# Attention logit as a plain sum and a relu-weighted sum, with selectors made on ScalarE

## What was changed

The logit becomes the plain sum of z plus the sum of max(z, 0) times `a2_bend`; the tables are rescaled to match. ScalarE takes the plain sums straight from PSUM; VectorE takes the relu sums straight from PSUM, two steps at a time on the half that ScalarE isn't reading, and weighs the messages directly behind them. The selectors move to ScalarE as relu(1 - |dst - i|) in two passes. The one-hots are made for eight steps at once from row loads of eight steps. The order of VectorE's operations within a group is new.

```diff
+            done(dve.tensor_scalar(fold[:, :], C.a2_row[:, :], 0.0, -0.8, ALU.is_ge, ALU.mult))
+            done(dve.tensor_scalar(C.a2_bend[:, :], fold[:, :], -6.0, -0.8, ALU.mult, ALU.add))
+            done(dve.tensor_scalar(fold[:, :], fold[:, :], 1.0, None, ALU.add))
+            done(dve.tensor_tensor(C.a2_row[:, :], C.a2_row[:, :], fold[:, :], ALU.mult))
...
-                    for g in range(GPB):
-                        waits(sp, hot_ready, k * GPB + (g - 1))
+                    for h in range(2):
+                        waits(sp, hot_ready, k * 2 + (h - 1))
...
ScalarE:
-                def sum_bent(at, g):
-                    for j in range(GROUP):
-                        n = g * GROUP + j
-                        total = act.activation(bent[:, j, :], bent[:, j, :], ACT.Copy,
-                                               accum_out=bent_sum[:, at, n:n + 1])
-                    total.then_inc(bent_summed, 1)
+                def selectors(at, g):
+                    waits(act, pair_summed, (k - 2) * (BATCH // 2) + (g - 1) % GPB * (GROUP // 2))
+                    for j in range(GROUP):
+                        n = g * GROUP + j
+                        far = act.activation(sel[:, g % 2, j, :], C.iota_free[:, :], ACT.Abs, scale=-1.0,
+                                             bias=dstc[:, at, n:n + 1])
+                    far.then_inc(away_ready, 1)
+                def sharpen(g, groups):
+                    act.wait_ge(away_ready, groups)
+                    act.activation(sel[:, g % 2, :, :], sel[:, g % 2, :, :], ACT.Relu, scale=-1.0,
+                                   bias=C.ones[:, 0:1]).then_inc(sel_ready, 1)
                 for g in range(GPB):
...
                     if norm and g == 3:
                         act.wait_ge(norm_step, k * NS + (10 - NS))
                         act.activation(prob[:, :], diff[:, :], ACT.Exp).then_inc(prob_ready, 1)
                     if logits:
                         act.wait_ge(z_ready, k * GPB + (g + 1))
-                        act.activation(bent[:, :, :], z_ps[g % 2][:, :, 0:D], ACT.Abs).then_inc(bare_ready, 1)
+                        waits(act, straight_summed, k * GPB + (g - 1))
                         for j in range(GROUP):
+                            if j == GROUP // 2:
+                                act.wait_ge(high_bent, k * GPB + (g + 1))
                             n = g * GROUP + j
+                            total = act.activation(unread[:, 0, g % 2, j, :], z_ps[g % 2][:, j, 0:D], ACT.Copy,
                                                    accum_out=straight_sum[:, par, n:n + 1])
+                            if j == GROUP // 2 - 1:
+                                total.then_inc(low_summed, 1)
                         total.then_inc(straight_summed, 1)
+                    if sums and g < GPB - 1:
+                        selectors(par, g + 1)
+                        sharpen(g + 1, (k - 2) * GPB + (g + 2))
...
VectorE:
+            def one_hots(k, h, packs):
+                if packs[0] == 0:
+                    dve.wait_ge(rows_in[h], k * 16 + 16)
+                    waits(dve, z_ready, k * GPB + (2 * h - 2))
+                for pack in packs:
+                    hots = dve.tensor_scalar(hot[:, h, pack, :, :], row_sb[:, h, :, pack // 3, :],
+                                             C.iota_part[:, pack % 3:pack % 3 + 1], None, ALU.is_equal)
...
+                def bend(g, js):
+                    for j in js:
+                        n = g * GROUP + j
+                        total = dve.scalar_tensor_tensor(out=unread[:, 1, g % 2, j, :], in0=z_ps[g % 2][:, j, 0:D],
+                                                         scalar=0.0, in1=C.a2_bend[:, :], op0=ALU.max,
+                                                         op1=ALU.mult, accum_out=bent_sum[:, par, n:n + 1])
+                    return total
...
+                for g in range(GPB):
+                    h = g // 2
...
+                    if logits and g % 2 == 1:
+                        one_hots(k + h, 1 - h, (3,))
+                    if logits:
+                        dve.wait_ge(z_ready, k * GPB + (g + 1))
+                        waits(dve, bent_summed, k * GPB + (g - 1))
+                        bend(g, (2, 3)).then_inc(high_bent, 1)
+                    if norm and g == 1:
+                        done(3)
+                        dve.tensor_tensor(top[:, :], before[:, :], after[:, :], ALU.max).then_inc(norm_step, 1)
+                    if norm and g == 3:
+                        done(8)
+                        dve.tensor_tensor(delta[:, :], carried_c[:, :], top[:, 0:1], ALU.subtract
                                           ).then_inc(norm_step, 1)
+                        dve.tensor_tensor(diff[:, :], logit[:, :], top[:, :], ALU.subtract).then_inc(norm_step, 1)
+                    if logits and g % 2 == 0:
+                        one_hots(k + h, 1 - h, (0,))
+                    if logits:
+                        dve.wait_ge(low_summed, k * GPB + (g + 1))
+                        bend(g, (0, 1)).then_inc(bent_summed, 1)
+                    if norm and g == 3:
+                        done(9)
+                        dve.tensor_scalar(diag[:, :], C.ident[0:BATCH, 0:BATCH], delta[:, 0:1], None, ALU.mult
+                                          ).then_inc(norm_step, 1)
+                    if logits:
+                        weigh(g)
                     if sums:
...
+                        add_step(g, 0, place)
```

More of the change, by code:

```diff
@@ L44 @@
 GPB = BATCH // GROUP
+HALF = BATCH // 2
 SPLITS = 3
@@ L538, in relation_tables @@
         b = K.sb("b", [P, D])
-        signs = K.sb("signs", [P, D])
+        fold = K.sb("fold", [P, D])
         tab = K.sb("tab", [P, 2, D])
@@ L602, in _ @@
                                    b[:, :].unsqueeze(1).to_broadcast([P, 2, D]), ALU.add))
+            done(dve.tensor_scalar(fold[:, :], C.a2_row[:, :], 0.0, -0.8, ALU.is_ge, ALU.mult))
+            done(dve.tensor_scalar(C.a2_bend[:, :], fold[:, :], -6.0, -0.8, ALU.mult, ALU.add))
+            done(dve.tensor_scalar(fold[:, :], fold[:, :], 1.0, None, ALU.add))
+            done(dve.tensor_tensor(C.a2_row[:, :], C.a2_row[:, :], fold[:, :], ALU.mult))
             done(dve.tensor_tensor(tab[:, :, :], tab[:, :, :],
                                    C.a2_row[:, :].unsqueeze(1).to_broadcast([P, 2, D]), ALU.mult))
-            done(dve.tensor_scalar(signs[:, :], C.a2_row[:, :], 0.0, 0.8, ALU.is_ge, ALU.mult))
-            done(dve.tensor_scalar(C.a2_sign[:, :], signs[:, :], -0.4, None, ALU.add))
             split3(dve, scratch[:, :, :], tab[:, :, :], *(parts[:, 1, :, s, :] for s in range(3)), done)
@@ L811, in attention @@
         dstc = K.sb("dstc", [P, 2, BATCH])
-        row_sb = K.sb("row_sb", [P, 2, GROUP, 2, P], BF16)
+        row_sb = K.sb("row_sb", [P, 2, HALF, 2, P], BF16)
         got = K.sb("got", [P, GPB, GROUP, 2, D])
-        hot = K.sb("hot", [P, 2, 4, GROUP, P], BF16)
-        bent = K.sb("bent", [P, GROUP, D])
-        unread = K.sb("unread", [P, 2, GROUP, D], BF16)
+        hot = K.sb("hot", [P, 2, 4, HALF, P], BF16)
+        unread = K.sb("unread", [P, 2, 2, GROUP, D], BF16)
         straight_sum = K.sb("straight_sum", [P, 2, BATCH])
@@ L850, in attention @@
         straight_summed = K.sem("straight_summed")
-        bare_ready = K.sem("bare_ready")
-        bent_ready = K.sem("bent_ready")
+        low_summed = K.sem("low_summed")
+        high_bent = K.sem("high_bent")
+        away_ready = K.sem("away_ready")
         bent_summed = K.sem("bent_summed")
@@ L896, in emit @@
                 if logits:
-                    for g in range(GPB):
-                        waits(sp, hot_ready, k * GPB + (g - 1))
-                        sp.dma_start(row_sb[:, g % 2, :, :, :].rearrange("p s f e -> p (s f e)"),
-                                     over_partitions(C.row_tab[bass.ds(k * BATCH + g * GROUP, GROUP), :]
+                    for h in range(2):
+                        waits(sp, hot_ready, k * 2 + (h - 1))
+                        sp.dma_start(row_sb[:, h, :, :, :].rearrange("p s f e -> p (s f e)"),
+                                     over_partitions(C.row_tab[bass.ds(k * BATCH + h * HALF, HALF), :]
                                                      .rearrange("(a s) w -> a (s w)", a=1))
-                                     ).then_inc(rows_in[g % 2], 16)
-                        if norm and g == 1:
+                                     ).then_inc(rows_in[h], 16)
+                        if norm and h == 0:
                             sums_tables(k, 1 - par)
                 elif par == 0:
-                    sp.wait_ge(hot_ready, NBATCH * GPB - 1)
+                    sp.wait_ge(hot_ready, NBATCH * 2 - 1)
                     sp.dma_start(row_sb[:, 0, :, :, :].rearrange("p s f e -> p (s f e)"),
-                                 over_partitions(C.row_tab[0:GROUP, :].rearrange("(a s) w -> a (s w)", a=1))
```

(129 more changed lines are left out.)

## What the kernel has to compute

```python
for l in range(2):
    xj = x[src]; xi = x[dst]
    attn_in = concatenate([xj, rf, xi], axis=-1)          # rf = rel_emb[edge_type]
    h = leaky_relu(attn_in @ A1_w[l] + A1_b[l], 0.2)
    e = h @ A2_w[l] + A2_b[l]                              # the logit of an edge
    alpha = segment_softmax(e, dst, n)
    gate = sigmoid(edge_conf * G_w[l] + G_b[l])
    msg = (alpha * gate)[:, None] * ((xj @ Wv_w[l] + Wv_b[l]) * rf)
    x = relu(segment_sum(msg, dst, n) + x @ W0_w[l] + W0_b[l])
```

## Baseline

| what | value |
|---|---|
| median of 3 runs | 7776.18 us (7775.69 to 7778.29) |
| the profiled execution's own time | 7760.55 us |
| its span | 7758.8 us |
| TensorE (PE) busy | 5989.5 us, 77% |
| GpSimd (POOL) busy | 5249.4 us, 68% |
| VectorE (DVE) busy | 5288.3 us, 68% |
| ScalarE (ACT) busy | 3704.1 us, 48% |

### Profiler output for the unedited kernel

One profiled execution on the slowest core, in us unless ns is written; L12 is line 12 of the kernel. 1 busy time (PEld: TensorE's weight loads), 2 busy tenths in 40 slices (PEclk: granted clock), 3 DMA queues, 4 the chain that ended last, 5 costly groups with the idle time before them and its releaser, 6 DMA issues. The chain is left out here.

```text
span 7758.8 us, 194351 instructions
## 1 busy us (share of the span) xinstructions
PE 5989.5 (77%) x46725; PEld 4980.0 (64%) x46725; DVE 5288.3 (68%) x15840; ACT 3704.1 (48%) x19399; POOL 5249.4 (68%) x5032
## 2 busy tenths in 40 slices
PE   1589999999999958999999999994255555555554
PEld 0278888888888836888888888883233333333332
DVE  3878888888888878888888888886533333333334
ACT  0367777777777735777777777773000000000002
POOL 0077777777777705777777777772477777777771
PEclk9999999999999979999999999996555555555556
DMA  5344444444454434444445445443311111111113
GB/s 125 102 140 143 142 144 144 142 144 143 140 145 142 142 109 146 143 142 144 143 143 144 142 141 143 143 141 112 98 53 53 53 53 53 53 53 53 53 53 108
DMA packets 709910, 894.58 MB, mean 115 GB/s; under 512 B 326063, under 2 KB 454999, under 8 KB 709847
## 3 DMA queue, kind: packets, MB, share of 16 engines
q0 software_dynamic: 214032, 548.99, 24.4%
q1 hardware_dynamic: 495815, 344.88, 16.0%
HBM read 824.24 MB, written 68.91 MB: 115 GB/s over the span
## 5 line engine op out<-in xcount | busy, mean ns | idle before, releaser
L927 POOL DMA_INDIRECT a_got<-source_tab,a_index x3328 | 3653.3, 1098 | 1021.5 <-issue 896.9
L964 PE MATMUL a_z_ps<-rel_tabs,a_hot 128*128 128x256 bf16 x16640 | 2370.5, 273 | 59.7 <-DVE a_hot L1068 40.0
L1330 PE MATMUL s_sum_ps<-s_got,s_sel 128*128 128x129 f32 x3328 | 1149.2, 478 | 1116.0 <-DVE s_sel L1346 910.2
L1312 POOL DMA_INDIRECT s_got<-h_tab,s_index x1664 | 1577.7, 948 | 509.4 <-issue 497.6
L1330 PEld LDWEIGHTS s_sum_ps<-s_got,s_sel 128*128 128x128 f32 x3328 | 800.3, 317 | 1464.8 <-DVE acc L1356 706.1
L964 PEld LDWEIGHTS a_z_ps<-rel_tabs,a_hot 128*128 128x128 bf16 x16640 | 1458.6, 98 | 252.0 <-issue 69.0
L1356 DVE TENSOR_TENSOR acc<-acc,s_sum_ps 128x129 f32 x1664 | 482.4, 290 | 1324.5 <-PE s_sum_ps L1330 1174.1
L1068 DVE TENSOR_SCALAR a_hot<-a_row_sb,iota_part 128x512 bf16<-128x512 bf16 x3336 | 1171.5, 352 | 118.6 <-DMA a_row_sb<-row_tab 118.0
L973 PE MATMUL a_z_ps<-a_got,ident 128*128 128x128 f32 x6656 | 1054.0, 291 | 133.5 <-DMA a_got<-source_tab,a_index 124.7
L1014 ACT ACTIVATE a_msg<-a_msg,a_wgt 128x128 f32<-128x128 f32 x3328 | 1064.8, 403 | 155.3 <-DVE a_wgt L1138 155.3
L1100 DVE SCALAR_TENSOR_TENSOR acc<-acc,a_shrink,a_sum_ps 128x129 f32 x3328 | 1109.5, 333 | 9.1 <-DVE acc L1100 2.9
(11 more groups left out here) (194 smaller groups left out, 5215.2 us busy)
## 6 DMA issues: line engine op xcount, KB each, us to landing
a_row_sb<-row_tab SPq DMA_DIRECT2D x834, 256.0 KB
a_got<-source_tab,a_index POOLq DMA_INDIRECT x3328
s_got<-h_tab,s_index POOLq DMA_INDIRECT x1664, 2.5
source_tab<-n_out SPq DMA_DIRECT2D x196, 128.0 KB, 1.7
own_tab<-n_out SPq DMA_DIRECT2D x196, 64.0 KB, 1.5
m_own<-own_tab SPq DMA_DIRECT2D x28, 448.0 KB, 3.7
a_gate<-gate_tab SPq DMA_DIRECT2D x416, 8.0 KB
skip_tab<-l_other SPq DMA_DIRECT2D x1, 6272.0 KB, 23.6
```

Of the source, the lines that this page charges most:

```text
L927: pool.indirect_dma_start(got[:, g, j, :, :].rearrange("p f d -> p (f d)"), None, C.source_tab, bass.IndirectOffsetOnAxis(ap=index[:, par, ...
L964: pe.matmul(z_ps[g % 2][:, j, :], hot[:, g % 2, pack, j, :], C.rel_tabs[:, n, :, :].rearrange("p f d -> p (f d)"), start=(n == 0 and j % 2 ...
L1312: pool.indirect_dma_start(got[:, g, j, 0:D], None, C.h_tab, bass.IndirectOffsetOnAxis(ap=index[:, par, n:n + 1], axis=0)).then_inc(got_in[ ...
L1330: mm = pe.matmul(sum_ps[j // 2][:, j % 2, 0:AW], sel[:, g % 2, j, :], got[:, g, j, :], start=True, stop=True)
```

## Timing with the edit

The edit cost 8.3% of the run time.

The changed kernel takes 8425.35 us (8408.03 to 8433.77), the kernel before 7777.24 us beside it: a ratio of 1.083, 95% interval 1.0811 to 1.0848. Shared out over 208 batches the 648 us are 3.1 us a batch.

A forecast was written before the change was run, and what follows sets the result against it. TensorE and GpSimd were both taken as limits at 22.4 us a batch. Waits of 2.0 and 0.4 us, less 0.8 to 0.9 idle, net 1.5 us times 208 batches: 312 us, giving 8090 us, range 7790 to 8320.

The forecast's parts named there:

- The direction: Whole kernel: slower, chance 0.76; faster by over 0.2% had 0.18, within 0.2% 0.06.
- the first mechanism: End of each batch: TensorE's transposes wait for late diff, prob and diag, standing still about 2.0 us a batch.
- The row maximum: Group 1: the row maximum moves behind a bending, for another 0.4 us a batch.
- TensorE's old idle time: Attention batches before the change: 0.8 to 0.9 us a batch, mostly late gathers, is absorbed by the new waits.
- Saved work worth little: Attention stage: TensorE and GpSimd both at their limit, 22.4 us a batch, so saving VectorE and ScalarE work gains little.
- the route named for the other side: Cheaper relu sums, early VectorE, gathers stretching less with half the row loads: batch 22.0 us, about 7690 us; faster 0.18.

## Looking back

### Why the prediction was right in kind and too small

The forecast was 8090 us, in a range of 7790 to 8320 us; the kernel took 8425.35 us against 7777.24 us, a loss of 648 us where 312 were forecast. The loss comes from two waits that the new orders made, each worth more than 400 us once the other is out of the way. One lies in VectorE's order: the last steps of the softmax chain (delta, diff and diag) now stand among and behind VectorE's relu sums of the last group (its bendings), and TensorE waits for them at the end of the batch. The other lies between VectorE's order and SyncE's: the row load, from which VectorE makes the one-hots, stands in SyncE's queue behind a wait for the last addition to the accumulator. With both put right and all moved work left where the change put it, the kernel took 7610.06 us, 1.9% less than the kernel before (7760.85 us beside it).

**The direction and the first mechanism: right.** The prediction said that TensorE would stand still about 2.0 us at the end of each batch, because diff, prob and diag now come behind the last group's bendings and sums: a chain of 3.2 us, of which the message sums cover 1.2. The trace shows 1.84 us in one batch and 98.3 us in 58 batches, 1.7 on average. In that batch the chain took 2.7 us (from the end of z at 1523.14 to the transposes at 1525.88) and the message sums covered 0.9 of it: both were set too large, and the errors nearly cancel. The same order put alone into the kernel before cost 297 us (8061.62 against 7764.5 us). The Trainium skill, PSUM — Partial Sum Buffer, section Engine vs sequencer instructions, says that the queues of ScalarE, VectorE and GpSimd are strictly first in, first out; the trace agrees, since VectorE sits idle 0.87 us ahead of the lower bending, until 1524.82, although the message sums for the additions that stand behind it in its queue ended at 1524.03.

**The row maximum: right in size, by luck.** The row maximum now stands behind a bending in group 1, and the forecast was 0.4 us a batch for it; the trace shows 0.5 (31.7 us in 58 batches), and putting the maximum back, with the last group's order already back, won 141 us, 0.7 a batch. But with the row load put right alone, and the maximum left behind the bending, TensorE idled only 0.6 us ahead of it in 62 batches. So the bending alone doesn't make this wait; it takes the late load, which the prediction did not have.

**The missing term: the row load.** This is the step that failed. The prediction's sum held only the two waits and TensorE's old idle time, net 1.5 us a batch, and counted the row loads only as a possible gain, since there are half as many. It did not follow SyncE's order. There the row load for the second half of a batch stands behind the small tables for the sums, and these wait for the last step addition of the batch before. In the kernel before a row load stood behind the same wait, but it fed one-hots that are made in group 1. Even so VectorE already waited 0.6 us a batch for row loads there, which the trace before the change shows (1000 to 2500 us):

```profile
DVE a_hot L1068 <- DMA a_row_sb<-row_tab: 40.5, 57, 1.6
```

Now the first one-hot of the half stands in the middle of group 0's bendings. With the softmax chain put back alone, VectorE waited 202.3 us in 63 batches for it, 3.2 us each, and the kernel stayed at 8054.98 us; issuing that load ahead of the small tables as well took 445 us more away, to 7610.06 us. With that load put right alone the changed kernel took 8112.66 us, near the forecast of 8090 us. In part that is luck: the slower clock, which the forecast left out, stands there in place of the row maximum.

**Why it didn't show.** In the changed kernel the wait for rows is only 59.1 us in 58 batches, because TensorE's standstill at the end of the batch delays the z of the next one, and this gives the load time to land. In the batch below VectorE's first bending starts 3.4 us behind the last addition (1527.87), and it waits 1.27 us for rows; with the softmax chain put back it started 1.7 us behind it in one batch (1520.12 against 1518.44), and the wait was 2.44 us.

```profile
1526.07 1.80 DVE L1102 SCALAR_TENSOR_TENSOR acc<-acc,a_shrink,a_sum_ps 128x129 f32 x4
...
1531.29 0.29 DVE L1110 SCALAR_TENSOR_TENSOR a_unread<-a_z_ps,a_bend 128x128 bf16<-128x128 f32 x1 [2.85 <-PE a_z_ps L977]
...
1533.06 0.48 DVE L1082 TENSOR_SCALAR a_hot<-a_row_sb,iota_part 128x1024 bf16<-128x1024 bf16 x1 [1.27 <-DMA a_row_sb<-row_tab]
```

Put right one at a time, the chain wins 370 us and the load 313 us, 683 together; both at once win 815. Each hides 132 us of the other.

**The clock: left out.** The prediction put nothing down for it. TensorE's granted clock was 1.00 over the stretch before and 0.94 after. With the row load put right alone, 33 matmuls of z ran 5.52 us at 0.50 behind a standstill of 1.85 us, and 2.86 us at 1.00 in another group. The Trainium skill, TensorE: Matmul & The Clock Gate, section What's actually happening, says that the clock has a throttled state of 1.2 GHz and a full one of 2.4 GHz; the rows agree, at 0.50 and 1.00. The softmax chain costs 503 us when the load is early, 2.4 us a batch. TensorE's rows give an account of it, as an estimate: with the chain late it stood still 109.4 us in 62.2 batches ahead of the transposes, 1.8 us each, where it has no such wait with the chain early, and its matmuls of z from one-hots took 17.5 us a batch (746.7 and 341.2 us) instead of 16.7 (787.5 and 365.7 us in 69.1 batches), so about 0.8 us go with the lower clock. No run takes the clock away by itself: filling the standstill with 14 matmuls brought no gain (8458.28 us), while the wait for rows rose to 106.8 us, and the same with the load put right wasn't tried.

**Saved work worth little: only half right.** The prediction held that GpSimd and TensorE were both at their limit. But a gather's time wasn't fixed: it fell from 1097 ns to 960 ns with both waits put right, and the batch from 22.4 to 21.7 us. It goes with the moved work and not with the order: 1087 ns in the kernel before with the late order alone, 945 to 1009 ns in every run of the changed kernel. TensorE's waits for gathered rows, 41.2 us before, are gone with both put right. So the route named for the other side (gathers that stretch less, 22.0 us a batch) is real in its outcome, and was covered by the two waits; that half as many row loads are the reason wasn't tested.

```profile
PE a_z_ps L973 <- DMA a_got<-source_tab,a_index: 41.2, 80, 1.2
```

### What to carry to other kernels

When a change reorders one engine, follow each wait through every queue that shares its semaphores, the transfer queue included: a load that could go early may stand behind an unrelated wait in that queue. A wait that looks small in the profile may be hidden behind a larger one, so after the first is removed, read the waits again before blaming the rest of the change. Short operations that another engine needs belong ahead of the long ones in an in-order queue, and a kernel that got slower may hold a gain that its orders cover.

### What was not expected of the hardware

- A gather instruction on GpSimd took 1097 ns in the mean before and 960 ns with the moved work and both waits put right, at about the same traffic (143 and 148 GB/s). What stretches it wasn't tried; the row loads (512 KB in place of 256 KB) are one of several things that differ.
- A one-hot of 128x1024 bf16 took 479 ns in the changed kernel where 128x512 took 352 ns in the kernel before: twice the work for 1.36 times the time.
- On VectorE the reading of an accumulated sum shows as an instruction of its own, 80 ns in the changed kernel, against 195 ns for the like on ScalarE (L1057).
